# A fused two-layer kernel on eight cores: other banks, other engines for copies, and another order of calls

## The diff under test

Keys and queries are turned into SC(t, 1) and SC(t, 0) instead of H(t) and G(t), and the causal rows of those two banks come later. The second half of each tile's turned probabilities is copied by VectorE instead of ScalarE. The dense product is made in two halves, by expert, in banks H(t) and G(t). The cross keys and values go to SC(1, 0) and SC(1, 1); the key blocks are made by VectorE, a tile at a time, and the value blocks by ScalarE. The residual's scaling moves from ScalarE to GpSimd. `context` multiplies with one instruction instead of two. Loads, splits and most calls from the first gate on are put in another order. The same products are computed.

The diff, cut to what changes and, in the lists of calls, the calls around it:

```diff
...
 def down_bank(u):
...
+def dense_bank(t, e):
+    return H(t) if e == 0 else G(t)
 def scatter_bank(t):
...
-CK, CV = SC(0, 0), SC(0, 1)
+CK, CV = SC(1, 0), SC(1, 1)
...
     load_chunk(4)
     sp.dma_start(norm0[:, :], a["norm0"]).then_inc(norm0_in, 16)
     load_chunk(5)
-    load_chunk(7)
-    sp.dma_start(w_late[:, :], a["w_late"]).then_inc(late_in, 16)
     load_chunk(6)
     load_chunk(8)
     load_chunk(9)
-    load_chunk(12)
-    load_chunk(14)
+    sp.dma_start(w_late[:, :], a["w_late"]).then_inc(late_in, 16)
+    load_chunk(7)
     load_chunk(10)
     load_chunk(11)
+    load_chunk(14)
     load_chunk(13)
+    load_chunk(12)
...
         sp.dma_start(out[t], y[:, t, :]).then_inc(stored, 16)
...
-    def ck_blocks():
-        act.wait_ge(ck_mm, 1)
-        for m in range(4):
-            last = copy(ckblk[:, m, :], ps[:, CK, 0:TOK], consts[:, 2 + m:3 + m])
-        last.then_inc(ck_r, 1)
+    def cv_blocks():
+        act.wait_ge(ck_mm, 2)
+        cv = ps[:, CV, 0:TOK].rearrange("p (t h e c) -> p t h e c", t=NT, h=PAIRS, e=2)
+        for b in range(2):
+            for e in range(2):
+                last = copy(cvblk[64 * e:64 * e + 64, :, b, :, e * CHD:(e + 1) * CHD],
+                            cv[64 * b:64 * b + 64, :, :, e, :])
+        last.then_inc(cv_r, 1)
...
-    def residual(t):
-        act.wait_ge(rms_r[0], t + 1)
-        copy(res[:, t, 0:D], res[:, t, 0:D], rms[:, 0, t:t + 1]).then_inc(x1_r, 1)
...
     def q_out(t):
...
-        copy(q_t[:, t, :, :], ps[:, G(t), 0:2 * P]).then_inc(qt_r, 1)
+        copy(q_t[:, t, :, :], ps[:, SC(t, 0), 0:2 * P]).then_inc(qt_r, 1)
...
-    def probs_t_out(t, k, c):
-        act.wait_ge(pt_mm[k], 2 * t + c + 1)
-        copy(sm[:, t, c, :], ps[:, SC(t, c), :]).then_inc(pt_r[k], 1)
+    def probs_t_out(t, k):
+        act.wait_ge(pt_mm[k], 2 * t + 1)
+        copy(sm[:, t, 0, :], ps[:, SC(t, 0), :]).then_inc(pt_r[0], 1)
...
     def scatter_out():
...
+        act.wait_ge(ht_mm, 1)
...
     gate(0)
     split_chunk(2)
     fused_v(0)
+    trig_out()
+    squares_f(0)
     split_ft(0)
+    mask_tables()
     gate(1)
-    squares_f(0)
-    trig_out()
-    mask_tables()
+    split_chunk(5)
     fused_v(1)
+    squares_f(1)
     squares_g(0)
     split_ft(1)
-    squares_f(1)
+    squares_g(1)
     trig_scale(0)
+    split_chunk(4)
+    trig_scale(1)
     fill_vblk(0)
-    squares_g(1)
-    split_chunk(7)
-    trig_scale(1)
-    split_chunk(4)
+    split_chunk(6)
     q_out(0)
+    split_chunk(8)
     fill_vblk(1)
     q_out(1)
+    split_chunk(9)
     probs(0, 0, 0)
-    residual(0)
     probs(0, 0, 1)
-    probs_t_out(0, 0, 0)
+    probs_t_out(0, 0)
     probs(1, 0, 0)
-    probs_t_out(0, 0, 1)
     probs(1, 0, 1)
-    probs_t_out(1, 0, 0)
-    probs_t_out(1, 0, 1)
+    split_chunk(7)
+    probs_t_out(1, 0)
+    split_chunk(10)
     ctx_t_out(0)
-    split_chunk(5)
-    split_chunk(8)
-    residual(1)
+    split_chunk(14)
+    split_chunk(11)
     ctx_t_out(1)
-    split_chunk(6)
+    cv_blocks()
+    split_chunk(13)
+    squares_x2(0)
     x2_t_out(0)
-    ck_blocks()
     cq_out(0)
-    split_chunk(9)
-    squares_x2(0)
     squares_x2(1)
     x2_t_out(1)
+    split_chunk(12)
+    cq_out(1)
     probs(0, 1, 0)
-    cq_out(1)
     probs(0, 1, 1)
-    probs_t_out(0, 1, 0)
-    probs_t_out(0, 1, 1)
+    probs_t_out(0, 1)
     probs(1, 1, 0)
     probs(1, 1, 1)
+    probs_t_out(1, 1)
     cctx_t_out(0)
-    probs_t_out(1, 1, 0)
-    probs_t_out(1, 1, 1)
+    squares_x3(0)
     mlp_high(0)
-    squares_x3(0)
     cctx_t_out(1)
-    split_chunk(10)
     tanh_part(0, 0)
     squares_x3(1)
     tanh_part(0, 1)
     mlp_high(1)
-    mlp_high(2)
-    tanh_part(0, 2)
-    split_chunk(12)
-    tanh_part(1, 0)
     scatter_out()
     split_h(0, 0)
+    tanh_part(0, 2)
     split_h(0, 1)
+    mlp_high(2)
+    tanh_part(1, 0)
     tanh_part(1, 1)
-    split_chunk(11)
     split_h(0, 2)
     tanh_part(1, 2)
     split_h(1, 0)
-    split_chunk(13)
+    split_h(1, 1)
     tanh_part(2, 0)
-    split_h(1, 1)
-    split_chunk(14)
+    split_h(1, 2)
     tanh_part(2, 1)
-    split_h(1, 2)
     split_h(2, 0)
     tanh_part(2, 2)
     split_h(2, 1)
+    few_high()
     split_h(2, 2)
-    few_high()
...
     def k_out(t):
...
-        k = ps[:, H(t), D:2 * D].rearrange("p (m n) -> p m n", m=2)
+        k = ps[:, SC(t, 1), 0:D].rearrange("p (m n) -> p m n", m=2)
...
+    def probs_t_out(t, k):
+        dve.wait_ge(pt_mm[k], 2 * t + 2)
+        dve.tensor_copy(sm[:, t, 1, :], ps[:, SC(t, 1), :]).then_inc(pt_r[1], 1)
...
-        for e in range(2):
-            last = dve.tensor_tensor(to[:, :, e, :], pv[:, :, e * width:(e + 1) * width],
-                                     inv[:, t, :, e:e + 1].to_broadcast([P, PAIRS, width]), ALU.mult)
-        last.then_inc(ctx_r[k], 1)
-    def cv_blocks():
+        pv = pv[:, :, 0:2 * width].rearrange("p h (e c) -> p h e c", e=2)
+        dve.tensor_tensor(to, pv, inv[:, t, :, :].unsqueeze(3).to_broadcast([P, PAIRS, 2, width]),
+                          ALU.mult).then_inc(ctx_r[k], 1)
+    def ck_blocks(t):
...
-        cv = ps[:, CV, 0:TOK].rearrange("p (t h e c) -> p t h e c", t=NT, h=PAIRS, e=2)
-        for b in range(2):
-            for e in range(2):
-                last = dve.tensor_copy(cvblk[64 * e:64 * e + 64, :, b, :, e * CHD:(e + 1) * CHD],
-                            cv[64 * b:64 * b + 64, :, :, e, :])
-        last.then_inc(cv_r, 1)
+        dve.tensor_tensor(ckblk[:, :, tile(t)], ps[:, CK, tile(t)].unsqueeze(1).to_broadcast([P, 4, P]),
+                          consts[:, 2:6].unsqueeze(2).to_broadcast([P, 4, P]), ALU.mult).then_inc(ck_r, 1)
...
     def add_dense(t):
...
-        dve.wait_ge(dense_mm, t + 1)
+        dve.wait_ge(dense_mm, 2 * t + 1)
...
-        weighted_sum(res[:, t, 0:D], ps[:, H(t), 0:D], pick[:, 0, t:t + 1], res[:, t, 0:D]).then_inc(x2_v, 1)
+        weighted_sum(res[:, t, 0:D], ps[:, dense_bank(t, 0), 0:D], pick[:, 0, t:t + 1], res[:, t, 0:D]).then_inc(x2_v, 1)
...
-        weighted_sum(res[:, t, 0:D], ps[:, H(t), D:2 * D], pick[:, 1, t:t + 1], res[:, t, 0:D]).then_inc(x2_r, 1)
+        dve.wait_ge(dense_mm, 2 * t + 2)
+        weighted_sum(res[:, t, 0:D], ps[:, dense_bank(t, 1), 0:D], pick[:, 1, t:t + 1], res[:, t, 0:D]).then_inc(x2_r, 1)
...
     split_lo(3)
     split_ft(0)
     fuse(1)
+    ones_in_blocks()
     fused_l(1)
     weigh(0)
     weigh(1)
-    ones_in_blocks()
     split_ft(1)
     rotary(0, 1)
     rotary(0, 0)
     k_out(0)
     rotary(1, 1)
     rotary(1, 0)
+    k_out(1)
     highest(0, 0, 0)
-    k_out(1)
     highest(0, 0, 1)
     highest(1, 0, 0)
     highest(1, 0, 1)
+    probs_t_out(0, 0)
     context(0, 0)
+    probs_t_out(1, 0)
     ctx_t_low(0)
     context(1, 0)
+    ck_blocks(0)
+    ctx_t_low(1)
     add_dense(0)
-    ctx_t_low(1)
-    cv_blocks()
+    ck_blocks(1)
     add_dense(1)
     highest(0, 1, 0)
     highest(0, 1, 1)
     highest(1, 1, 0)
     highest(1, 1, 1)
+    probs_t_out(0, 1)
+    split_left_lo()
     context(0, 1)
+    probs_t_out(1, 1)
     add_cross(0)
     context(1, 1)
     mlp_low(0)
...
     mlp(0, 0)
     mlp(0, 1)
     mlp_low(1)
+    few_norm_out()
+    h_low(0, 0)
+    mlp(0, 2)
+    h_low(0, 1)
     mlp_low(2)
-    few_norm_out()
-    mlp(0, 2)
     mlp(1, 0)
-    h_low(0, 0)
-    h_low(0, 1)
     mlp(1, 1)
     h_low(0, 2)
     mlp(1, 2)
     h_low(1, 0)
+    h_low(1, 1)
     mlp(2, 0)
-    h_low(1, 1)
-    split_left_lo()
+    h_low(1, 2)
     mlp(2, 1)
-    h_low(1, 2)
     h_low(2, 0)
+    add_many(0)
     mlp(2, 2)
     h_low(2, 1)
+    few_low()
     h_low(2, 2)
-    add_many(0)
-    few_low()
     add_few(0)
     add_few(1)
     add_many(1)
...
+    def residual(t):
+        pool.wait_ge(rms_r[0], t + 1)
+        pool.tensor_scalar(res[:, t, 0:D], res[:, t, 0:D], rms[:, 0, t:t + 1], None, ALU.mult).then_inc(x1_r, 1)
...
     places()
     qkv_scales()
     few_tokens()
+    root_both(0)
+    root_both(1)
     root(0, 0)
-    root_both(0)
+    split_lo(4)
+    split_lo(5)
+    split_lo(6)
+    split_lo(9)
+    split_lo(8)
+    residual(0)
+    cross_q_weights()
+    split_lo(7)
+    root(0, 1)
+    residual(1)
+    split_lo(10)
+    root(2, 0)
+    root(2, 1)
+    split_lo(11)
     gathers()
-    root_both(1)
-    split_lo(4)
-    root(0, 1)
-    split_lo(5)
-    cross_q_weights()
-    root(2, 0)
-    split_lo(7)
-    root(2, 1)
-    split_lo(9)
-    split_lo(6)
-    split_lo(8)
     root(3, 0)
+    split_lo(13)
     mlp_factors(0)
-    split_lo(10)
     root(3, 1)
     mlp_factors(1)
     split_lo(12)
-    split_lo(11)
-    split_lo(13)
     few_factors()
...
         idle_product(H(t))
...
-        pe.wait_ge(pt_r[1], 1)
+        pe.wait_ge(pt_r[0], NT + 1)
         idle_product(SC(0, 0))
...
-    def ctx_kv():
+    def ctx_keys():
...
-        pe.wait_ge(pv_mm[0], 1)
-        mm(ps[:, CK, 0:TOK], w_ckv[:, 0:C], c_t[:, :])
+        pe.wait_ge(pt_r[0], NT)
+        mm(ps[:, CK, 0:TOK], w_ckv[:, 0:C], c_t[:, :]).then_inc(ck_mm, 1)
```

(109 more changed lines are left out.)

## The program it belongs to

```python
# layer 0: one head over the memory, then a gate
m = memory @ W_mem.T; c = softmax(x @ m.T / 16) @ m
x = rmsnorm(x + sigmoid(concat(x, c) @ W_gate.T + b) * c)
# layer 1
xn = rmsnorm(x)
q, k, v = split(where(vm, xn @ v_qkv, xn @ l_qkv))     # vm: the expert of each token
q, k = rotary(q), rotary(k)
x = x + where(vm, a @ v_dense, a @ l_dense)            # a = sdpa(q, k, v, causal), 16 heads of 16
ck, cv = split(memory @ ckv_w)
x = x + sdpa(rmsnorm(x) @ cq_w, ck, cv) @ cdense_w     # 16 heads of 8
mi = rmsnorm(x)
x = x + where(vm, (silu(mi @ v_gate) * (mi @ v_up)) @ v_down,
                  (silu(mi @ l_gate) * (mi @ l_up)) @ l_down)   # inner width 688
```

## Where the time went without the edit

| | before |
|---|---|
| median of 3 runs | 81.08 us (80.77 to 81.37) |
| profiled execution, its time | 81.25 us |
| its span | 79.1 us |
| TensorE matmul busy | 71.9 us (91%) |
| VectorE busy | 47.0 us (59%) |
| ScalarE busy | 50.3 us (64%) |
| GpSimd busy | 33.7 us (43%) |
| HBM read | 8.12 MB |

### One profiled run, no edit

One profiled execution on the slowest core, in us unless ns is written; L12 is line 12 of the kernel. 1 busy time (PEld: TensorE's weight loads), 2 busy tenths in 40 slices (PEclk: granted clock), 3 DMA queues, 4 the chain that ended last, 5 costly groups with the idle time before them and its releaser, 6 DMA issues.

```text
span 79.1 us, 1742 instructions; the slowest of 8 cores (77.9 to 79.1 us)
## 1 busy us (share of the span) xinstructions
PE 71.9 (91%) x621; PEld 59.7 (75%) x621; DVE 47.0 (59%) x135; ACT 50.3 (64%) x123; POOL 33.7 (43%) x44
## 2 busy tenths in 40 slices
PE   3989499999999988999998799998999999999960
PEld 3977287586897857887896458877898897998950
DVE  2004395899949898603597706334567759996260
ACT  6016433729889996795999895739577699641200
POOL 3900002000194385000391599997951929900000
PEclk9999999999999999999999999999999999999999
DMA  0799999920999502400000004887600000000002
GB/s 0 248 205 184 303 317 304 310 81 8 253 222 303 211 12 24 166 0 0 0 0 0 8 0 104 180 285 204 202 11 0 0 0 0 0 8 0 0 34 98
DMA packets 3321, 8.48 MB, mean 107 GB/s; under 512 B 369, under 2 KB 882, under 8 KB 3314
## 3 DMA queue, kind: packets, MB, share of 16 engines
q1 hardware_dynamic: 3314, 8.38, 36.7%
HBM read 8.12 MB, written 0.26 MB: 106 GB/s over the span
## 4 chain that ended last, share of the span: by engine, by line
PE 73%; DMA 9%; ACT 8%; DVE 4%; SPq 1%; issue 1%; DVEq 0%
PE ps L1059 61%; DMA gxf<-in_gxf 9%; PE ps L1300 6%; ACT w_hi L340 4%; PE ps L1438 3%; ACT ckblk L340 2%; DVE top L772 2%; PE ps L1201 1%; ACT ctx_hi L340 1%; DVE kblk L767 1%; ACT sm L468 1%; DVE y L648 1%; PE ps L1356 1%; SPq L311 1%; ACT res L340 0%
## 5 line engine op out<-in xcount | busy, mean ns | idle before, releaser
L943 POOL TENSOR_TENSOR w_lo<-stage,w_hi 128x1024 fp32r<-128x1024 f32 (+2 forms) x9 | 18.8, 2109 | 12.0 <-ACT w_hi L340 12.0
L1059 PE MATMUL ps<-w_lo 128*128 128x256 f32 x33 | 8.9, 383 | 1.4 <-DVE w_lo L651 1.4
L340 ACT ACTIVATE w_hi<-stage 128x1024 fp32r<-128x1024 f32 (+2 forms) x10 | 9.1, 916 | 0.2 <-DMA stage<-in_w_gu 0.2
L1059 PEld LDWEIGHTS ps<-w_lo 128*128 128x128 f32 x33 | 6.4, 248 | 2.2 <-DVE w_lo L651 1.4
L1059 PE MATMUL ps<-w_hi,t_hi 128*128 x18 | 7.5, 416 | 0.0
L772 DVE TENSOR_REDUCE top<-ps 128x8 fp32r<-128x512 f32 x8 | 5.2, 686 | 3.2 <-PE ps L1059 3.2
L947 POOL TENSOR_TENSOR rms<-mean_sq,minus_half 128x1 f32<-128x1 f32 x6 | 3.4, 561 | 8.8 <-ACT sm L355 6.0
L1059 PE MATMUL ps<-w_lo,t_hi 128*128 x18 | 6.7, 371 | 0.0
L1059 PE MATMUL ps<-qkv_hi,t_hi 128*128 128x512 f32 (+1 forms) x16 | 5.7, 357 | 0.0
L340 ACT ACTIVATE sm<-ps 128x512 f32<-128x512 f32 x8 | 4.7, 599 | 1.4 <-PE ps L1300 1.4
L1059 PE MATMUL ps<-qkv_lo,t_hi 128*128 128x512 f32 (+1 forms) x16 | 5.4, 338 | 0.0
(11 more groups left out here) (215 smaller groups left out, 193.0 us busy)
## 6 DMA issues: line engine op xcount, KB each, us to landing
stage<-in_w_gu SPq DMA_DIRECT2D x4, 512.0 KB, 7.3
stage<-in_w_qkv SPq DMA_DIRECT2D x4, 384.0 KB, 8.9
stage<-in_w_down SPq DMA_DIRECT2D x2, 512.0 KB, 4.8
stage<-in_w_gu SPq DMA_DIRECT2D x2, 352.0 KB, 4.0
stage<-in_w_dense SPq DMA_DIRECT2D x1, 512.0 KB, 11.0
xw<-in_xw SPq DMA_DIRECT2D x1, 384.0 KB, 4.3
w_late<-in_w_late SPq DMA_DIRECT2D x1, 384.0 KB, 7.4
gxf<-in_gxf SPq DMA_DIRECT2D x1, 314.0 KB, 7.1
```

The lines of the kernel that those rows point to most:

```text
L340: return act.activation(out_, in_, ACT.Copy, scale=scale)
L943: pool.tensor_tensor(lo, raw(n), f32(hi), ALU.subtract).then_inc(w_lo_r[n % RING], 1)
L1059: return pe.matmul(o, lhs, rhs, start=start, stop=stop, skip_group_check=True)
```

## Measured

The kernel now needs 1.2% more time.

The changed kernel takes 81.98 us (median of 22 runs, 81.30 to 85.20) against 80.90 us for the kernel before (22 runs). The ratio is 1.0119, 95% interval 1.0097 to 1.0142: slower by 1.2%, about 1 us. Its profiled execution took 81.31 us, so it is one of the quicker ones, with a span of 79.3 us. (Executions in which one die was slowed down are left out of the ratio.)

What follows compares the result with a forecast made beforehand. The prediction took TensorE, close to full, as the bound and ScalarE as the second limit. Opening 0, before the cross scores 0.4 less, cross attention 0.6 less, MLP 0.4 more gave 80.5 us, 8 times in 10 between 78.9 and 82.2.

Steps and rivals of the forecast that it cites:

- The opening: Before the first exponentials: ScalarE takes five splits instead of two, other calls come 0.5 to 1 us later, paid back; 0.
- a rival of it (82.4 us): Chunk 9's split precedes the first exponential, its load waits for GpSimd; a transfer 1.5 us late, unabsorbed, gives 82.4 us.
- the second tile's keys: Opening: they no longer queue behind a 0.69 us maximum, paying back rotation, value blocks and causal rows 0.5 to 1 us later.
- ScalarE's account: Between first attention and cross scores: 4.1 us of ScalarE work go, about 3.7 us come; 0.4 us less.
- The cross attention: Cross attention gains 0.5 to 1 us, as ScalarE has two copies and one split less; 0.6 us less in the sum.
- The MLP: Bound by TensorE, plus or minus 0.5 us; 0.4 us more for waits, GpSimd's chunk 13 split preceding first-tile norm factors.
- the four terms: Opening 0, before the cross scores 0.4 us less, cross attention 0.6 us less, MLP 0.4 us more.

## Looking back

### Why the prediction was wrong

**The main cause.** The changed kernel is slower because its load list asks for the late weights and for chunk 7 behind chunk 9, whose buffer is not free before 26 to 27 us, while the new order of ScalarE's calls wants chunks 9, 7 and 14 soon after. DMA moved 1 GB/s between 22 and 28 us and was then 92% busy until 36 us, so the transfers came late. ScalarE, with the exponentials and the copies of probabilities and context behind those splits in its list, stopped for them, and TensorE waited for ScalarE. With those two loads asked for ahead of chunk 9 and nothing else altered, the changed kernel took 79.97 us instead of 81.98, 1.0% under the 80.84 us of the kernel before on that chip.

**How much a stop costs.** In the changed kernel's profiled execution, by core: the sum of ScalarE's stops for weight transfers between 29 and 39 us (those of 0.15 us and more), and by how much the stage from first gate to cross scores was longer than the 29.94 us that it takes when the loads are asked for early.

| core | stops, us | stage longer by, us | difference |
|---|---|---|---|
| 0 | 2.92 | 1.85 | 1.07 |
| 1 | 1.72 | 0.62 | 1.10 |
| 2 | 1.92 | 0.89 | 1.03 |
| 3 | 2.85 | 1.49 | 1.36 |
| 4 | 2.53 | 1.50 | 1.03 |
| 5 | 2.26 | 1.13 | 1.13 |
| 6 | 2.90 | 1.72 | 1.18 |
| 7 | 2.25 | 1.12 | 1.13 |

About 1.1 us of stops is absorbed, and beyond that every microsecond lengthens the stage by about one; the two stages behind it are the same on all cores within 0.02 us. With the load of chunk 14 asked for still later, the four cores whose clock stayed full had 2.63 to 4.52 us of stops, and again 1.05 to 1.41 us of them were absorbed.

The kernel's time is that of the slowest of eight cores, and the stops differ from core to core. The difference between the longest and the shortest core's span, median over the executions, was 1.95 us in the changed kernel, 0.95 us with the loads early and 1.20 us in the kernel before. It is not the longest stop alone that counts: in the profiled execution core 7 ended last with 2.25 us of stops, because its first context gate product started last (13.35 us; core 0, with 2.92 us of stops, started it at 12.38 us).

**Step by step.**

- The opening, forecast as 0. This is the step that failed. The prediction saw that chunk 9's split stands ahead of the first exponential and that its load waits for GpSimd, but made a rival of it (82.4 us) and, without a reason, put it at nothing in the sum. That rival came near in time, but not by its own path, a late chunk 9 alone: on three cores ScalarE stopped for chunk 9 by 0.15 us or less, and for chunk 7 by 1.1 to 1.3 us. What stands behind a waiting load waits too, so chunk 7 was asked for late, and the transfers crowded together made chunk 14 late as well. Up to the cross scores the forecast was 0.4 us less; measured was 1.43 us more in the mean. With the loads early the same stage is 0.14 us longer than before.
- That the second tile's keys, no longer behind a maximum, pay back the heavier opening: as a sum, right where no load is late. From the first gate to the first context copy it took 23.86 us before, 23.48 us with the loads early, and 23.87 to 24.78 us in the changed kernel. That it was the keys that paid, and not another of the moved calls, was not tested by itself.
- ScalarE's account between the first context copy and the cross scores, 4.1 us out and 3.7 us in, 0.4 less. This step failed too. Before, the stretch took 5.94 us; in the changed kernel 6.46 to 7.19 us. Taking each core's stop for chunk 14 (0.59 to 1.33 us) off gives 5.85 to 5.87 us, but that is arithmetic: with the loads early, where such stops were 0.36 us at most, the stretch took 6.46 us on every core, 0.52 us more than before. The account left out the split of chunk 6 (1.05 us at 40.33 us in the kernel before), so ScalarE was relieved of more than was forecast. But what ScalarE then waited for was TensorE, 0.42 us ahead of the second context copy and 0.80 us ahead of the cross queries. A balance of ScalarE's work alone could not give the length of this stretch.
- The cross attention, 0.6 us less: 0.65 us less measured (10.66 to 10.01), though two transposes, which took 0.22 us of the MLP's stage before, now stand in this one. Right.
- The MLP, 0.4 us more by new waits: wrong in sign. GpSimd's split ahead of the norm factors did come (54.45 us, 1.30 us long), but the first tanh came 1.70 us after the start of the stage on the profiled core, against 1.61 us before, and the stage fell from 22.54 to 22.21 us, of which 0.22 are the two transposes that left it.

So without the late transfers the four terms measured 0.4 less for the opening, 0.5 more for ScalarE's stretch, 0.6 less for the cross attention and 0.3 less for the MLP: 0.8 us less in all, where the prediction had 0.6 less. That this sum is near is luck, since two of the terms had the wrong sign and the opening's gain was not forecast. The term for the transfers, left at zero, was larger than any of them: 1.3 us of the first stage in the mean over the cores (31.23 against 29.94 us), and 2.0 us of the kernel's time.

### What to carry to other kernels

When calls that use loaded data move forward, read the load list as a queue of its own: ask for each load when its buffer comes free, and put nothing that could start behind one that must wait. A silent stretch in the DMA row followed by a full one is the sign, and two lines can be worth more than the whole rearrangement. On several cores a transfer that lands just in time in one profiled core is not safe: compare the idle times of the same call on all cores, since the slowest one sets the time.

### What the runs showed of the hardware that was not expected

With the load of chunk 14 asked for later, TensorE's granted clock fell on cores 1, 2, 6 and 7, and not on 0, 3, 4 and 5. Windows of that kernel on core 2, then on core 4:

```profile
40.00:42.00 2.00, 0.04 (x1) 0.00 (x0) 0.08 (x1) 1.96 (x4) 1.96 (x2) 1.00 0.68 229
42.00:44.00 2.00, 1.63 (x10) 1.46 (x11) 1.97 (x5) 1.92 (x7) 0.00 (x0) 0.86 0.01 4
44.00:46.00 2.00, 2.00 (x11) 1.91 (x11) 0.73 (x2) 0.38 (x1) 0.57 (x1) 0.50 0.00 0
```

```profile
40.00:42.00 2.00, 0.07 (x1) 0.00 (x0) 0.00 (x0) 1.86 (x4) 2.00 (x2) 1.00 0.52 131
...
44.00:46.00 2.00, 2.00 (x27) 1.30 (x26) 0.83 (x2) 1.17 (x6) 0.57 (x1) 1.00 0.00 0
```

TensorE was all but idle from 40 to 42 us on both (0.04 and 0.07 us busy). On core 2 the granted clock was then at 0.50, the lower level of 1.2 GHz, from 44 to 46 us, and the same dense products took longer than just before. The timeline of TensorE there:

```profile
42.34 0.28 PE L1067 MATMUL ps<-dense_hi,ctx_hi 128*128 128x256 f32 x1
...
44.18 0.41 PE L1067 MATMUL ps<-dense_hi,ctx_hi 128*128 128x256 f32 x1
```

On all eight cores TensorE stood idle there until the second context copy came: for 1.80 to 2.00 us on the four whose clock fell, for 2.05 and 2.07 us on cores 5 and 4, and for 0.51 and 1.35 us on cores 0 and 3. So an idle stretch of about 2 us cost the clock on some cores and not on others that run the same program and were idle a little longer. The lower clock showed only after the work had come back. The Trainium skill, page "TensorE: Matmul & The Clock Gate", section "What's actually happening", has these two levels and says that how busy the engine has lately been decides between them; core 2 agrees. Why cores 4 and 5 kept their clock no run here shows.
